# A selective-scan kernel on eight cores: where B is turned, how the states are summed, and how long two PSUM pairs are held

## Chip, cores and metric

One Trainium2 chip, all 8 cores, each on one image of the batch; nothing passes between the cores. The metric is the device time of the slowest core in microseconds (us), lower is better.

## What is computed

`x` is (8, 64, 64, 96). Layer 0 is a group norm, an input projection to 192 channels, a depthwise 3x3 convolution with SiLU, and then a selective scan over the 4096 pixels, in four directions (the two diagonal orders and their reverses). Layer 1 is attention and a quantized feed-forward. The change lies in the scan, cut here to what matters (`ch`: 192 channels, `n`: 16 states, `k`: 4 directions):

```python
x_dbl = einsum('bkdl,kcd->bkcl', xs, x_proj_weight)      # dts, B, C of each time step
delta = softplus(dts @ dt_projs_weight + bias)
def step(h, inp):
    u_t, d_t, B_t, C_t = inp
    h = h * exp(d_t[..., None] * A) + (d_t * u_t)[..., None] * B_t[:, :, None, :]
    return h, einsum('bkdn,bkn->bkd', h, C_t)            # y
y = ys + D * xs                                          # then the four directions are added
```

## The kernel before

The scan is done in 32 chunks of 512 time steps (4 directions, `K_ORDER`, times 8 chunks). A chunk has 12 steps (`STEPS`, L34); step s takes one of 6 groups of 32 channels (`g`) and 8 of the 16 states (`pr`), in the order of groups 4, 5, 0, 1, 2, 3 for `pr` 0 and again for `pr` 1. A step holds 128 partitions (4 states by 32 channels) times 2 states `a`.

What each engine does for one step:

- ScalarE (ACT): `decays` (L699), two exponentials of 128x512, the factor on the old state.
- TensorE (PE): `fill` (L965), 32 matmuls in tiles of 64 rows by 32 columns, each two passes, so 64 matmul records and 64 weight loads; it multiplies `delta*u` by a diagonal layout of B and leaves the drive of the step in two PSUM banks, a bank pair.
- VectorE (DVE): two scans of 128x512 (L1265), which read the drive from the pair.
- GpSimd (POOL): `weigh` (L282), the states times C.
- TensorE again: `sum_states` (L975), which adds the 4 states of a step by a matmul with `gather` (128 rows by 32 columns), one for each `a`, into PSUM bank 6 (groups 0 to 3) or the lower 64 partitions of bank 7 (groups 4 and 5).

Eight banks: pairs 0 to 2 (banks 0 to 5) hold drives, banks 6 and 7 (`Y_BANK`) the sums. Two other things borrow a drive pair once in each chunk: the turn, which transposes `delta*u` of the next chunk (`turn_du`, L947), and the projection for the chunk after next (`project`, L928 and L929). `TAKES` (L38) says which scan each one waits for: the value is the item whose pair the key takes over, and `pair_free` (L909) waits for that item's scan, or, for a pair taken over from the turn or the projection, until ScalarE has read it. `AHEAD` is 3: decays run three steps ahead.

The order on TensorE is written out by hand in `PE_PLAN` (L46). "turn v" and "fill s" and "project v" are as above; "next s" is fill s of the next chunk; "sum b a" sums batch b of four steps of this chunk for state half a; "late a" is the last batch of the chunk before. ScalarE's order is the loop over steps in its `body` (L701 on) with `ACT_AT` and `SAVE_AT`: at step `du` it saves the turned `delta*u` (L662), at 5 it copies the sums out of banks 6 and 7 (`copy_sums`, L673), at `copy` it copies B and C out of the projection (`copy_bc`, L648) and does two softplus (`softplus`, L638) with two table loads, at `bt` it saves the turned B (L655). `decays` of step s waits until the chunk before has summed the batch of s, as it writes over those states. GpSimd also multiplies `delta` by `u` (`times_u`, L506, for the chunk after next, at steps 9 and 10) and adds the sums to the result (`add_sums`, L512 and L515).

B takes a way of its own: `copy_bc` copies it to `bc_raw`; `turn_b` (L931) turns it with 8 matmuls of 16 rows by 64 columns into the upper half of bank 7; `save_bt` copies it back into `bc_raw`; SyncE (SP) stores it in runs of 32 bytes (`store_b`, L388), and loads it back as the diagonal layout (`load_b`, L406). SyncE's queue is in order: `prepare` (L435).

Of the kernel before, what the change touches and what calls it, by code (L numbers as in the profile page):

```python
# [7 lines left out]
ALU = mybir.AluOpType  # L8
ACT = mybir.ActivationFunctionType
AX_X = mybir.AxisListType.X  # L10
P = 128
# [4 lines left out]
T = 512  # L16
# [21 lines left out]
TAKES = {"turn": 0, 3: 1, 4: 2, 5: 3, 6: "turn", "project": 4, 7: 5, 8: 6, 9: 7, 10: 8, 11: "project"}  # L38
# [37 lines left out]
def build(nc, io, out):  # L76
    ctx = ExitStack()
    with ctx:
# [127 lines left out]
        y_st = [cv(T) for _ in range(2)]  # L206
        f_dram = [[nc.dram_tensor("b_runs%d%d" % (par, pr), (FLEN,), F32, kind="Internal").ap() for pr in range(NPR)] for par in range(2)]
# [81 lines left out]
        BT_ROWS = slice(DHI, P)  # L289
# [8 lines left out]
        def steps(h, k):  # L298
            return slice((h * NB + k) * TB, (h * NB + k + 1) * TB)
# [5 lines left out]
        COPIES = (4, 2, 2, 2)  # L305
# [9 lines left out]
        class Chunk:  # L315
# [17 lines left out]
            def b_t(self):  # L333
                return bc_raw[self.r0:self.r0 + TB, 0:P // TB * NB * NS].rearrange("p (h k n) -> p h k n", h=2, n=NS)
# [21 lines left out]
        def _(sp):  # L356
# [22 lines left out]
            def image():  # L379

                def store_c(ch):
                    wait_apart(sp, bc_copied, ch.n(1, 1))
                    if not ch.early:
                        for pr in range(NPR):
                            wait_apart(sp, c_loaded[pr], ch.n(16 * NJ, -16 * NJ))
                    sp.dma_start(c_dram[ch.par], bc_raw[ch.d0 + NS:ch.d0 + 2 * NS, :]).then_inc(bc_stored, 16)

                def store_b(ch, pr):  # L388
# [4 lines left out]
                    for q in range(NQ):  # L393
                        h, r0 = q * QD // TB, q * QD % TB
                        spots = bass.AP(to.tensor, to.offset + q * QD * TROW, [[TROW + RUN, QD], [QRUN, NB], [1, RUN]])
                        sp.dma_start(spots, ch.b_t()[r0:r0 + QD, h, :, pr * RUN:(pr + 1) * RUN]).then_inc(b_written[pr], 16)
# [19 lines left out]
                def spread(ch, dst, first_row, loaded):  # L416
                    wait_apart(sp, bc_stored, ch.n(16, 16))
# [17 lines left out]
                def prepare(nx, then):  # L435
                    store_delta(nx)
                    load_b(nx, 0)
# [4 lines left out]
                    if then:  # L442
                        store_c(then)
                        for pr in range(NPR):
                            store_b(then, pr)
                    load_b(nx, 1)
                    load_c(nx, 1)
                def pre(ch, nx):
# [12 lines left out]
                    for pr in range(NPR):  # L461
                        store_b(nx, pr)
# [25 lines left out]
        def _(pool):  # L488
# [10 lines left out]
            def image():  # L499
# [7 lines left out]
                def add_sums(ch):  # L507
# [3 lines left out]
                    pool.wait_ge(y_copied, y_count(COPIES, ch, COPIES[ch.kk] - 1))  # L511
# [66 lines left out]
        def _(act):  # L578
# [52 lines left out]
            def image():  # L631
# [8 lines left out]
                def copy_bc(ch):  # L640
                    act.wait_ge(pre_filled, ch.n(2, 1))
                    if not ch.first:
                        act.wait_ge(bc_stored, ch.n(16, 0))
                        for written in b_written:
# [3 lines left out]
                    act.activation(bc_raw[r, :], bank(2 * ch.made_in)[r, :], ACT.Copy).then_inc(bc_copied, 1)  # L648

                def save_bt(ch):  # L650
                    act.wait_ge(b_turned, ch.n(1, 1))
                    if not ch.first:
                        for written in b_written:
                            act.wait_ge(written, ch.n(16 * NQ, 0))
                    act.activation(ch.b_t(), bank(Y_BANK + 1)[BT_ROWS, 0:2 * NB * NS].rearrange("p (h k n) -> p h k n", h=2, n=NS), ACT.Copy).then_inc(bt_saved, 1)  # L655

# [6 lines left out]
                def pre(ch, nx):  # L663
# [7 lines left out]
                    save_bt(nx)  # L671
                    decays(ch, 2)
                def copy_sums(ch):  # L673
# [4 lines left out]
                    act.wait_ge(summed, ch.n(3, 3))  # L678
                    if ch.kk == 2:
                        act.activation(lo, bank(Y_BANK), ACT.Copy).then_inc(y_copied, 1)  # L680
                        act.activation(hi, bank(Y_BANK + 1)[0:DHI, :], ACT.Copy).then_inc(y_copied, 1)
                    else:
# [3 lines left out]
                        act.activation(y_st[1][r, :], bank(Y_BANK + 1)[0:DHI, :], ACT.Copy).then_inc(y_copied, 1)  # L686
# [805 lines left out]
```

## Time and profile before

| | |
|---|---|
| median of 3 runs | 1325.8 us (1314.69 to 1337.76) |
| the profiled execution's own time | 1322.21 us |
| its span on the slowest core, 4 | 1320.4 us (others from 1298.9 us) |
| busy: PE, DVE, POOL, ACT | 1141.2, 1084.0, 992.8, 856.4 us |
| mean granted TensorE clock, cores 0 to 7 | 0.930 to 0.941 |

The span holds about 123 us before the first scan, the 32 chunks, and some 200 us behind them (layer norms, attention, feed-forward). Busy time is time in which an engine executes; what the page calls idle before a group is the time in which that engine had nothing running just before one of the group's instructions, with the one that released it. "issue" means that it waited for nothing that the profile shows.

### The profile page before, as it was taken

The page shows a single profiled execution, that of the slowest core. Times are in us where ns is not written, and L with a number is a line of the kernel's source. Part 1 is how long each engine was busy: PE and PEld are TensorE (multiplying, and loading weights), DVE is VectorE, ACT ScalarE, POOL GpSimd, SP SyncE. Part 2 cuts the span into 40 slices and gives each one's busy share as a digit, 9 for nine tenths or more (in the row PEclk, how much of TensorE's full clock was granted, in tenths as well). Part 3 has the DMA queues.
Part 4 walks back from the last instruction along what each step waited for, and adds up shares of the span by engine and source line. Part 5 has one row for each costly group of instructions (what it writes and reads, how often), then busy time and mean ns, then how long its engine had stood idle before and what let it go on. Part 6 is the DMA issues. An engine that isn't in the chain of part 4 may idle for free.

```text
span 1320.4 us, 63362 instructions; the slowest of 8 cores (1298.9 to 1320.4 us)
## 1 busy us (share of the span) xinstructions
PE 1141.2 (86%) x27916; PEld 619.7 (47%) x27916; DVE 1084.0 (82%) x1123; ACT 856.4 (65%) x1325; POOL 992.8 (75%) x580
## 2 busy tenths in 40 slices
PE   6926989999989998888999988999998887799676
PEld 3404545555555554545555544555554444122363
DVE  3782988999989998888899999899899899466366
ACT  3464767777776676667776777677766654488134
POOL 2722888999998898888998888888898798135321
PEclk7966999999999999999999999999999899699855
DMA  5004555455555555554555545555555454000001
GB/s 150 1 0 111 128 153 135 130 150 142 136 150 134 133 138 128 130 129 129 130 145 137 149 129 129 129 145 146 139 151 131 119 148 108 0 1 1 0 1 48
DMA packets 142348, 145.04 MB, mean 110 GB/s; under 512 B 67599, under 2 KB 102032, under 8 KB 142076
## 3 DMA queue, kind: packets, MB, share of 16 engines
q1 hardware_dynamic: 142076, 141.00, 42.0%
q8 instruction: 221, 3.62, 1.2%
q14 instruction: 51, 0.42, 0.1%
HBM read 122.57 MB, written 18.35 MB: 107 GB/s over the span
## 4 chain that ended last, share of the span: by engine, by line
PE 55%; DVE 17%; issue 16%; POOL 6%; ACT 3%; SPq 1%; DMA 1%; POOLq 0%; DVEq 0%; ACTq 0%
PE ps L965 24%; DVE arena L1265 13%; PE ps L975 13%; PE ps L928 5%; PE ps L929 4%; PE ps L939 2%; POOL arena L282 2%; POOL arena L540 1%; ACT arena L699 1%; PE ps L1139 1%; DVE arena L268 1%; POOL arena L574 1%; DVE u_hi L1249 1%; PE ps L888 1%; PE ps L947 1%
## 5 line engine op out<-in xcount | busy, mean ns | idle before, releaser
L1265 DVE TENSOR_TENSOR_SCAN arena<-arena,ps 128x512 f32<-128x512 f32 x768 | 909.9, 1252 | 114.4 <-PE ps L965 111.1
L282 POOL TENSOR_TENSOR arena<-arena 128x1024 f32<-128x1024 f32 x384 | 759.4, 1992 | 106.5 <-DVE arena L1265 104.4
L965 PE MATMUL ps<-arena 64*32 64x128 f32 x24576 | 486.3, 282 | 97.6 <-issue 61.7
L699 ACT ACTIVATE arena<-arena,expA 128x512 f32<-128x512 f32 x768 | 485.1, 713 | 106.7 <-PE ps L975 100.8
L965 PEld LDWEIGHTS ps<-arena 64*32 64x32 f32 x24576 | 369.8, 106 | 342.9 <-issue 338.3
L975 PE MATMUL ps<-arena,gather 128*32 128x512 f32 x1536 | 270.8, 619 | 9.4 <-POOL arena L282 7.4
L662 ACT ACTIVATE arena<-ps 128x256 f32<-128x256 f32 x64 | 31.3, 491 | 123.4 <-PE ps L947 123.2
L928 PE MATMUL ps<-u_lo,xw_lo 128*128 128x512 f32 x128 | 75.0, 669 | 25.5 <-DVEq L150 25.4
L975 PEld LDWEIGHTS ps<-arena,gather 128*32 128x32 f32 x1536 | 45.9, 109 | 95.8 <-issue 81.9
L506 POOL TENSOR_TENSOR arena<-arena,u_hi 128x512 f32<-128x512 f32 x32 | 41.0, 1280 | 40.5 <-ACT arena L638 40.5
L929 PE MATMUL ps<-u_hi,xw_hi 128*128 128x512 f32 x128 | 67.6, 610 | 0.0
L574 POOL TENSOR_TENSOR arena<-arena 128x512 f32<-128x512 f32 x16 | 32.5, 2059 | 26.9 <-ACT arena L605 26.9
L545 POOL TENSOR_TENSOR arena<-arena,power 128x4 f32<-128x4 f32 x8 | 8.1, 1011 | 50.8 <-DVE arena L1314 50.8
L638 ACT ACTIVATE arena<-ps,dtb 128x512 f32<-128x512 f32 x64 | 42.0, 686 | 5.7 <-PE ps L929 5.3
L550 POOL TENSOR_TENSOR arena<-arena,power 128x4 f32<-128x4 f32 (+1 forms) x12 | 16.6, 1382 | 37.4 <-DVE arena L1353 37.3
L638 ACT ACT_TABLE_LOAD x32 | 41.1, 1283 | 1.3 <-DMA delta_rows<-arena 0.7
L699 ACT ACT_TABLE_LOAD x32 | 41.1, 1283 | 0.6
L506 POOL TENSOR_TENSOR arena<-arena,u_lo 128x512 f32<-128x512 f32 x32 | 41.3, 1289 | 0.0
L929 PEld LDWEIGHTS ps<-u_hi,xw_hi 128*128 128x128 f32 x128 | 25.4, 198 | 32.7 <-issue 32.7
L655 ACT ACTIVATE arena<-ps 64x128 f32<-64x128 f32 x32 | 8.8, 274 | 48.2 <-PE ps L939 48.1
L928 PEld LDWEIGHTS ps<-u_lo,xw_lo 128*128 128x128 f32 x128 | 20.0, 194 | 41.6 <-issue 41.6
L904 PE MATMUL ps<-arena 96*128 96x512 f32 x90 | 38.8, 592 | 0.0
(157 smaller groups left out, 950.0 us busy)
## 6 DMA issues: line engine op xcount, KB each, us to landing
arena<-delta_rows SPq DMA_DIRECT2D x384, 128.0 KB, 3.2
arena<-b_runs SPq DMA_DIRECT2D x256, 128.0 KB
arena<-c_rows SPq DMA_DIRECT2D x256, 128.0 KB, 3.2
delta_rows<-arena SPq DMA_DIRECT2D x32, 256.0 KB, 3.0
delta_rows<-arena SPq DMA_DIRECT2D x32, 128.0 KB, 3.8
b_runs<-arena SPq DMA_DIRECT2D x256, 4.0 KB, 2.0
b_runs<-arena SPq DMA_DIRECT2D x4, 512.0 KB, 5.6
arena<-in_x SPq DMA_DIRECT2D x4, 384.0 KB, 7.0
```

What stands on the lines that cost most here:

```text
L282: return eng.tensor_tensor(ch.weighed(s)[:, :, flip], ch.span(s)[:, :, flip], c_row[:, :, flip], ALU.mult)
L506: pool.tensor_tensor(by_block(du[v]), in_time(t_l[v]), in_time(u_lo[:, ch.dir, cols] if v else u_hi[:, cols]), ALU.mult).then_inc(du_done, 1)
L574: pool.tensor_tensor(acc_lo[:, c, :], acc_lo[:, c, :], product[:, m % NSLOT, :], ALU.add).then_inc(added, 1)
L638: act.activation(t_l[v], bank(2 * ch.made_in + v), ACT.Softplus, bias=dtb[:, 1 - v, ch.k:ch.k + 1]).then_inc(delta_done, 1)
L662: act.activation(du_t[ch.par][:, :, d], bank(2 * ch.turned_in + v)[:, 0:NB * w].rearrange("p (k d) -> p k d", d=w), ACT.Copy).then_inc(dut ...
L699: act.activation(ch.span(s, a), delta_rep[:, g, :], ACT.Exp, scale=expA[:, ch.k, i:i + 1]).then_inc(decay_ready, 1)
L904: mm = pe.matmul(bank(c).rearrange("p (r w) -> p r w", w=W), wconv[:, t, :], xT_img[:, c * ROWS + dy:c * ROWS + dy + ROWS, dx:dx + W], sta ...
L928: pe.matmul(bank(2 * ch.made_in + v), xw_lo[:, ch.k, out], u_lo[:, ch.dir, cols], start=True, stop=False)
L929: pe.matmul(bank(2 * ch.made_in + v), xw_hi[:, ch.k, out], u_hi[:, cols], start=False, stop=True).then_inc(pre_filled, 1)
L965: mm = pe.matmul(to, du_t[ch.par][rows, k, g * CW:(g + 1) * CW], spots[rows, j, :, :], start=True, stop=True)
L975: mm = pe.matmul(bank(bk)[row:row + CW, :], gather[:, :], ch.weighed(s, a), start=(s == first_step(g) and a == 0), stop=(s == last_step(la ...
L1265: dve.tensor_tensor_scan(ch.span(s, a)[:, flip], ch.span(s, a)[:, flip], driven[:, :, a][:, flip], before, ALU.mult, ALU.add).then_inc(sca ...
```

## The change

B is turned inside the bank pair of the turn, on all 128 partitions, at "turn 0" of the chunk just ahead of its use, and saved by ScalarE at step 1 to a buffer of its own, one for even and one for odd chunks; `bc_raw` is kept in blocks of time so that one transpose takes 128 columns, and C is stored with two DMAs that undo that order. The states are summed in two batches of six steps in place of three of four. Groups 4 and 5 go to bank 7 in two halves of time: the first 256 columns to partitions 0 to 63, the last 256 to partitions 64 to 127, so each of their matmuls becomes two of 256 columns. The turn keeps its pair until fill 5 (before: fill 6); the projection takes the pair of step 3 and keeps it until fill 9 (before: of step 4, until fill 11). The orders of TensorE, ScalarE, GpSimd and SyncE follow.

```diff
-TAKES = {"turn": 0, 3: 1, 4: 2, 5: 3, 6: "turn", "project": 4, 7: 5, 8: 6, 9: 7, 10: 8, 11: "project"}
+TAKES = {"turn": 0, 3: 1, 4: 2, 5: "turn", "project": 3, 6: 4, 7: 5, 8: 6, 9: "project", 10: 7, 11: 8}
 TAKES_BEFORE = {0: 9, 1: 10, 2: 11}
-ACT_AT = {"du": 2, "copy": 8, "bt": 9}
-POOL_AT = {"times_u": (9, 10)}
-PE_PLAN = ("turn 0", "late 0", "fill 3", "turn 1", "fill 4", "late 1", "fill 5", "fill 6", "project 0", "fill 7", "project 1",
-           "fill 8", "sum 0 0", "fill 9", "turn_b", "fill 10", "sum 0 1", "fill 11", "sum 1 0", "next 0", "sum 1 1", "next 1", "next 2")
+ACT_AT = {"du": 1, "copy": 6}
+POOL_AT = {"times_u": (8, 9)}
+PE_PLAN = ("turn 0", "turn 1", "fill 3", "late 0", "fill 4", "fill 5", "late 1", "project 0", "fill 6", "project 1", "fill 7",
+           "fill 8", "fill 9", "sum 0 0", "fill 10", "sum 0 1", "fill 11", "next 0", "next 1", "next 2")
...
+        b_cols = [cv(NB * NS).rearrange("p (k n) -> p k n", n=NS) for _ in range(2)]
...
+        def b_turn(ch):
+            return bank(Y_BANK + 1 if ch.first else 2 * ch.turned_in)[:, NB * DHI:NB * DHI + NB * NS]
...
-        COPIES = (4, 2, 2, 2)
+        COPIES = (5, 3, 3, 3)
+        Y_HI = [(slice(h * DHI, (h + 1) * DHI), slice(h * T // 2, (h + 1) * T // 2)) for h in range(2)]
...
-                    sp.dma_start(c_dram[ch.par], bc_raw[ch.d0 + NS:ch.d0 + 2 * NS, :]).then_inc(bc_stored, 16)
+                    for h in range(HALVES):
+                        sp.dma_start(c_dram[ch.par][:, h * NB * TB:(h + 1) * NB * TB].rearrange("n (k t) -> n k t", t=TB),
+                                     by_block(bc_raw[ch.d0 + NS:ch.d0 + 2 * NS, :])[:, h, :, :]).then_inc(bc_stored, 16)
...
                 def prepare(nx, then):
                     store_delta(nx)
+                    for pr in range(NPR):
+                        store_b(nx, pr)
                     load_b(nx, 0)
...
                         store_c(then)
-                        for pr in range(NPR):
-                            store_b(then, pr)
...
                 def save_bt(ch):
                     act.wait_ge(b_turned, ch.n(1, 1))
                     if not ch.first:
+                        act.wait_ge(du_turned, ch.n(2, 1))
+                    if not ch.early:
                         for written in b_written:
-                            act.wait_ge(written, ch.n(16 * NQ, 0))
+                            act.wait_ge(written, ch.n(16 * NQ, -16 * NQ))
...
+                    act.activation(b_cols[ch.par], b_turn(ch).rearrange("p (k n) -> p k n", n=NS), ACT.Copy).then_inc(bt_saved, 1)
...
-                        act.activation(y_st[1][r, :], bank(Y_BANK + 1)[0:DHI, :], ACT.Copy).then_inc(y_copied, 1)
+                        for rows, cols in Y_HI:
+                            act.activation(y_st[1][r, cols], bank(Y_BANK + 1)[rows, cols], ACT.Copy).then_inc(y_copied, 1)
...
                 def decays(ch, s):
-                        act.wait_ge(summed, ch.n(3, s // 4 - 2))
+                        act.wait_ge(summed, ch.n(NPR, pr + 1 - NPR))
...
                     elif taken == "turn" and nx:
+                        wait_apart(pe, bt_saved, nx.n(1, 1))
                         wait_apart(pe, dut_saved, nx.n(2, 2))
...
                 def turn_b(ch):
                     wait_apart(pe, bc_copied, ch.n(1, 1))
-                    if not ch.first:
-                        wait_apart(pe, bt_saved, ch.n(1, 0))
                     r = slice(ch.d0, ch.d0 + NS)
-                    for h in range(2):
-                        for k in range(NB):
-                            at = (h * NB + k) * NS
-                            mm = pe.matmul(bank(Y_BANK + 1)[BT_ROWS, at:at + NS], bc_raw[r, steps(h, k)], ident[r, r], start=True, stop=True)
+                    for k in range(NB):
+                        mm = pe.transpose(b_turn(ch)[:, k * NS:(k + 1) * NS], bc_raw[r, k * P:(k + 1) * P], ident[r, r])
...
                 def sum_states(ch, batch, a):
-                    wait_weighed(lambda eng, *w: eng.wait_ge(*w), pe, ch, 4 * batch + 3)
-                    for s in range(4 * batch, 4 * batch + 4):
+                    wait_weighed(lambda eng, *w: eng.wait_ge(*w), pe, ch, NG * batch + NG - 1)
+                    def gather_rows(out, moving, s, g):
+                        return pe.matmul(out, gather[:, :], moving, start=(s == first_step(g) and a == 0), stop=(s == last_step(lambda p, q: q == g) and a == 1))
+                    for s in range(NG * batch, NG * batch + NG):
                         g = STEPS[s][1]
+                        if g < NG - 2:
+                            mm = gather_rows(bank(Y_BANK)[CW * g:CW * (g + 1), :], ch.weighed(s, a), s, g)
+                        else:
+                            for rows, cols in Y_HI:
+                                row = rows.start + CW * (g - (NG - 2))
+                                mm = gather_rows(bank(Y_BANK + 1)[row:row + CW, cols], ch.weighed(s, a)[:, cols], s, g)
```

## Rows read from the trace of the kernel before

**Rows 1.** The page, parts 1 and 4: busy time, and the chain that ended last.
```profile
PE 1141.2 (86%) x27916; PEld 619.7 (47%) x27916; DVE 1084.0 (82%) x1123; ACT 856.4 (65%) x1325; POOL 992.8 (75%) x580
...
PE ps L965 24%; DVE arena L1265 13%; PE ps L975 13%; PE ps L928 5%; PE ps L929 4%; PE ps L939 2%; POOL arena L282 2%; POOL arena L540 1%; ACT arena L699 1%; PE ps L1139 1%; DVE arena L268 1%; POOL arena L574 1%; DVE u_hi L1249 1%; PE ps L888 1%; PE ps L947 1%
```
**Rows 2.** Groups by line and shape, 155.5 to 1094.1 us: busy, mean ns | idle before.
```profile
L1265 DVE TENSOR_TENSOR_SCAN arena<-arena,ps 128x512 f32<-128x512 f32 x721 | 855.4, 1253 | 84.3 <-PE ps L965 83.2
L282 POOL TENSOR_TENSOR arena<-arena 128x1024 f32<-128x1024 f32 x360 | 711.8, 1992 | 98.3 <-DVE arena L1265 96.2
...
L965 PE MATMUL ps<-arena 64*32 64x128 f32 x23040 | 453.3, 281 | 79.5 <-issue 59.2 <-DVE arena L1265 18.5
...
L975 PE MATMUL ps<-arena,gather 128*32 128x512 f32 x1448 | 254.8, 616 | 5.8 <-POOL arena L282 3.8 <-issue 2.0
```
**Rows 3.** Timeline of DVE, the chunk whose first scan starts at 659.7 us.
```profile
658.57 22.43 DVE L1265 TENSOR_TENSOR_SCAN arena<-arena,ps 128x512 f32<-128x512 f32 x19
681.53 4.79 DVE L1265 TENSOR_TENSOR_SCAN arena<-arena,ps 128x512 f32<-128x512 f32 x4 [0.52 <-PE ps L965]
686.64 4.79 DVE L1265 TENSOR_TENSOR_SCAN arena<-arena,ps 128x512 f32<-128x512 f32 x4 [0.32 <-PE ps L965]
```
**Rows 4.** Timeline of PE in the same chunk: start, duration, work.
```profile
664.60 1.18 PE L965 MATMUL ps<-arena 64*32 64x128 f32 x64 [0.32 <-DVE arena L1265]
665.71 0.66 PE L947 MATMUL ps<-ident,arena 128*128 128x128 f32 x4
...
669.29 2.23 PE L965 MATMUL ps<-arena 64*32 64x128 f32 x128 [0.15 <-DVE arena L1265]
...
675.38 1.13 PE L928 MATMUL ps<-u_lo,xw_lo 128*128 128x512 f32 x2
...
677.29 1.20 PE L965 MATMUL ps<-arena 64*32 64x128 f32 x64
678.42 1.91 PE L975 MATMUL ps<-arena,gather 128*32 128x512 f32 x8
680.26 1.20 PE L965 MATMUL ps<-arena 64*32 64x128 f32 x64
681.38 1.10 PE L939 MATMUL ps<-ident,arena 16*64 16x16 f32 x16
682.41 1.20 PE L965 MATMUL ps<-arena 64*32 64x128 f32 x64
...
686.50 1.06 PE L975 MATMUL ps<-arena,gather 128*32 128x512 f32 x8
687.50 1.19 PE L965 MATMUL ps<-arena 64*32 64x128 f32 x64
```
**Rows 5.** Waits of all engines, 155.5 to 1094.1 us: total us, times, longest.
```profile
DVE arena L1265 <- PE ps L965: 83.2, 117, 2.2
...
PE ps L965 <- issue: 59.2, 66, 2.2
```
**Rows 6.** Timeline of ACT in the chunk of rows 3.
```profile
670.58 0.57 ACT L680 ACTIVATE u_lo<-ps 128x512 f32<-128x512 f32 x1
...
671.79 3.79 ACT L699 ACTIVATE arena<-arena,expA 128x512 f32<-128x512 f32 x6
675.49 0.57 ACT L648 ACTIVATE arena<-ps 32x512 f32<-32x512 f32 x1
...
677.37 1.26 ACT L638 ACTIVATE arena<-ps,dtb 128x512 f32<-128x512 f32 x2
678.65 1.28 ACT L699 ACT_TABLE_LOAD   x1
```
**Rows 7.** Timeline of SP's queue in the same chunk.
```profile
670.70 2.75 SPq L414 DMA_DIRECT2D arena<-b_runs  x4
```
**Rows 8.** Timeline of PE in two other chunks: pauses inside a fill.
```profile
538.56 1.12 PE L965 MATMUL ps<-arena 64*32 64x128 f32 x52 [1.26 <-issue]
...
571.64 0.46 PE L965 MATMUL ps<-arena 64*32 64x128 f32 x15 [1.51 <-issue]
```
**Rows 9.** DMA queues, 155.5 to 1094.1 us: packets, MB, share of 16 engines.
```profile
q8 instruction: 202, 3.31, 1.6%
```

More of the change, by code:

```diff
@@ L702, in body @@
                     for s in range(NSTEP):
-                        for v in range(2):
-                            if nx and s == ACT_AT["du"]:
+                        if nx and s == ACT_AT["du"]:
+                            save_bt(nx)
+                            for v in range(2):
                                 save_du(nx, v)
@@ L709, in body @@
                             begin_softplus(then)
-                        if then and s == ACT_AT["bt"]:
-                            save_bt(then)
                         if s + AHEAD < NSTEP:
@@ L970, in sum_states @@
                         pe.wait_ge(y_copied, y_count(COPIES, previous(ch), COPIES[previous(ch).kk]))
-                    wait_weighed(lambda eng, *w: eng.wait_ge(*w), pe, ch, 4 * batch + 3)
-                    for s in range(4 * batch, 4 * batch + 4):
+                    wait_weighed(lambda eng, *w: eng.wait_ge(*w), pe, ch, NG * batch + NG - 1)
+                    def gather_rows(out, moving, s, g):
+                        return pe.matmul(out, gather[:, :], moving, start=(s == first_step(g) and a == 0), stop=(s == last_step(lambda p, q: q == g) and a == 1))
+                    for s in range(NG * batch, NG * batch + NG):
                         g = STEPS[s][1]
-                        bk, row = (Y_BANK, CW * g) if g < 4 else (Y_BANK + 1, CW * (g - 4))
-                        mm = pe.matmul(bank(bk)[row:row + CW, :], gather[:, :], ch.weighed(s, a),
-                                       start=(s == first_step(g) and a == 0), stop=(s == last_step(lambda p, q: q == g) and a == 1))
+                        if g < NG - 2:
+                            mm = gather_rows(bank(Y_BANK)[CW * g:CW * (g + 1), :], ch.weighed(s, a), s, g)
+                        else:
+                            for rows, cols in Y_HI:
+                                row = rows.start + CW * (g - (NG - 2))
+                                mm = gather_rows(bank(Y_BANK + 1)[row:row + CW, cols], ch.weighed(s, a)[:, cols], s, g)
                     if a == 1:
@@ L987, in pre @@
                     fill(ch, 1)
-                    turn_b(nx)
                     fill(ch, 2)
@@ L1000, in body @@
                         elif what == "late" and not ch.first:
-                            sum_states(before, 2, *at)
+                            sum_states(before, NPR - 1, *at)
                         elif what == "turn" and nx:
@@ L1004, in body @@
                                 pair_free(ch, what)
+                                turn_b(nx)
                             turn_du(nx, *at)
@@ L1009, in body @@
                             project(then, *at)
-                        elif what == "turn_b" and then:
-                            turn_b(then)
                         elif what == "next" and nx:
@@ L1272, in add_last @@
                     lo, hi, u0, u1, r = y_parts(ch)
[L1273 removed]
+                    dve.wait_ge(summed, ch.n(NPR, NPR))
                     dve.wait_ge(y_copied, y_count(COPIES, ch, 0))
                     dve.tensor_tensor(lo, bank(Y_BANK), lo, ALU.add).then_inc(y_saved, 1)
[L1276 removed]
+                    for rows, cols in Y_HI:
+                        dve.tensor_tensor(hi[:, cols], bank(Y_BANK + 1)[rows, cols], hi[:, cols], ALU.add).then_inc(y_saved, 1)
                 chunks(dve, body, pre)
```

32 lines of the change are left out of this document (9 added, 23 removed).

## The prediction

> **What bounds the kernel now.** I read the page first, then groups, waits and timelines of the stretch that holds the chunks. On the page DVE is busy for 82% and PE for 86% of the span, and in the chain that ended last PE's fills (L965, 24%) and sums (L975, 13%) stand beside DVE's scans (L1265, 13%) [rows 1]: two engines take turns in setting the end. The groups say how. From 155.5 to 1094.1 us DVE ran 721 scans, 30.0 chunks of 24, so a chunk takes 31.3 us. DVE idled 84.3 us of that before scans, 83.2 us of it for PE's fills [rows 2], [rows 5]; that is 2.8 us a chunk. Nothing else holds DVE: while unheld it starts a scan every 1.175 us (19 in 22.43 us, the last one's tail of 0.08 us taken off) [rows 3], which makes 28.2 us for a chunk. A DVE wait is never made good, since DVE has no slack. So the stage lies between 28.2 us a chunk and whatever PE allows.
>
> The 2.8 us have two parts. The chunk at 659.7 us is a clean one: its waits are 0.52 us before step 9 and 0.32 us before step 11 [rows 3], and with what was left over it took 29.3 us. The waits stand where PE has to do a fill after each scan with only two pairs in turn, and something long lies between the fills: a sum of 1.84 us (start to next start, 678.42 to 680.26), a projection of 1.91 us (675.38 to 677.29), turn_b of 1.03 us (681.38 to 682.41) [rows 4]. The other 2.0 us a chunk come from pauses within PE's own stream, shown as waits for "issue": 59.2 us in 66 pauses [rows 5], of 1.26 and 1.51 us in the middle of a fill in the two chunks shown [rows 8]. They are absent in the clean chunk. In the same stretch the instruction queue moved 202 packets with 3.31 MB [rows 9], 16 KB each, 6.7 a chunk; PE's stream is the large one, so I take the pauses for PE waiting for its instructions.
>
> **The change, priced on PE.** A fill costs 1.13 us before other work (677.29 to 678.42), 1.04 us before another fill (two take 2.23 us, one 1.19), and can start 0.15 us behind the scan that frees its pair (row at 669.29) [rows 4]. A sum over four column groups of 32 costs 1.00 us (686.50 to 687.50); one that uses only two of them for two rounds costs 1.84 us [rows 4], so a further round of 512 columns is 0.84 us. In the new batch of six the four half-matmuls of groups 4 and 5 go to four different column groups, a round of 256 columns, and groups 0 to 3 make a round of 512. No row shows a 256-column round here. Below, it can cost nothing; above, it costs 0.84 us for each pair that doesn't overlap, 1.7 us with no overlap at all. I take half a round, 0.42 us, since overlap of four groups and cost by columns are what both sum rows show: 1.42 us for each sum. A chunk had 2 of 1.84 and 4 of 1.00 us, 7.7 us; it will have 4 of 1.42, 5.7 us. turn_b falls from 16 matmul records in 1.03 us to 4 transposes; four larger ones take 0.66 us [rows 4], so I take 0.3 us (0.1 to 0.66), saving 0.7 us, and it moves to where PE is idle, between scans 0 and 1. PE has 2.7 us less to do per chunk.
>
> **The new order, stepped.** Time runs from the chunk's first scan; scan step s is due at 2.35 s and frees its pair for a start at 2.35 s + 2.58. Turn 0 with turn_b and turn 1 fill 2.85 to about 4.3, all done before fill 3 may start; their reads by ACT (three copies) end near 5, and fill 5 waits for them much later. Fill 3 starts at 4.93, late 0 at 6.06, fill 4 at 7.48 (scan 2 allows 7.28), fill 5 at 8.52, late 1 at 9.65, project 0 at 11.07 (scan 3 allows 9.63), fill 6 at 12.98, project 1 at 14.11, fill 7 at 16.02. Fill 7 ends at 17.21, its scan starts at 17.28 and was due at 16.45: 0.8 us late. From fill 3 to fill 7 PE is never idle; that is the new critical piece, and what is late next is PE itself. Fill 8 ends at 18.25 (due 19.63). Fill 9 waits until ACT has read the projection: late 1 ends at 11.1, then ACT does decays 6 and 7 (0.63 us an exponential [rows 6], 2.5 us), the sums' copies (two of 0.5 to 0.6, the second now split into two of some 0.35: 1.25 us), decays 8 (1.26), the copy of B and C (0.57), a table load (1.28) and two softplus (1.26) [rows 6], to 19.2. So fill 9 ends at 20.5 against 21.98 due. Then sum 0 0, fill 10 (ends 23.1, due 24.3), sum 0 1 (ends 24.5), fill 11 (ends 25.7, due 26.7), next 0 (26.8, due 29.0). The two-way sums and turn_b that made the late fills 9 and 11 are gone, with 1.0 to 1.4 us of slack in their place. Decays 9 come after the second table load, 21.1 against 21.98; in the first direction copy_sums does two more copies (1.1 us), which takes 0.2 us a chunk there, 1.5 us in all. GpSimd has twelve products that start 1.95 us apart, two of times_u and two adds of some 1.3 us each, 28.5 us; it stays under the period, and late 0 comes 2 us after its last product.
>
> A chunk without pauses is then 28.2 + 0.83 = 29.0 us, 0.3 us less than the clean one now.
>
> **SyncE.** store_b (eight DMAs) and store_delta now go ahead of load_b(next, 0), which will be issued near 14 us in place of 11 [rows 7]; its four issues take 2.75 us [rows 7], and next 0 needs the data at 25.7, so 9 us are left for landing. Behind it stand the loads of delta, which wait for decays 7, 9 and 11 anyway. The C store becomes two DMAs of 256-byte pieces, some 0.5 us of queue; its data is needed 15 us later. Cover gone, each us there would be a us on the chunk. I cost them at nothing.
>
> **The pauses.** They decide. Now some hit where PE has slack; in the new order the piece from 4.9 to 17.2 us takes each in full. Bounds: none a chunk (the clean one), or 2.0 us as now. They come where fills crowd: now fills 3 to 6 stand in 6.9 us (664.60 to 671.52) [rows 4], 552 records of matmuls and loads with the small work, 80 per us. In the new order the densest 7 us hold fills 3 to 5 and two sums, 448 records, 63 per us, and the turn leaves PE nearly idle for 3 us ahead of it. I take 1.25 us within the piece, and 0.25 us for pauses longer than the slack behind it.
>
> The Trainium skill, page "Runtime: NRT & Kernel Launch", section "Instruction fetch mechanics", says that an engine refills in blocks of 16 KiB while it runs and that crossing into a new block is mostly hidden. By that the pauses would be no cost before or after. The packet size agrees [rows 9]; the 59.2 us do not.
>
> **Sum.** 29.0 + 1.25 + 0.25 = 30.5 us against 31.3 in the profiled execution, 0.8 us a chunk over 31 chunks: 25 us. The prologue is a draw (turn_b 0.7 us shorter, one more DMA issue ahead of B). At the end the last two sums cost 0.42 us more each and DVE adds one more operation: +1 us; the copies in the first direction are within the rounding. The execution's own time is 1322.2 us, of which 1320.4 is span: 1322.2 - 25 + 1 = 1298. The median of the three runs is 3.6 us above the profiled one, so this is 2.1% under it.
>
> **Rivals.**
> - *The pauses are as long as now and all exposed.* For: PE's instruction count hardly changes, and its new critical piece is unbroken. Against: the lower density. 29.0 + 2.0 + 0.25 = 31.25 us: 1322 us.
> - *The pauses nearly vanish.* For: the clean chunks. Against: 6.7 refills a chunk remain, and fills 4 and 5 still touch. 29.1 us: 2.2 us x 31 = 68 less, 1255 us. The page of the Trainium skill named above speaks for this one.
> - *ACT becomes late.* Decays 6 now wait for late 1, and the softplus stands before decays 9, with 0.9 us to spare. If ACT is 1.5 us slower than stepped, 0.6 to 1.0 us return each chunk: 1298 + 25 = 1323 us.
> - *Slower: the halves don't overlap.* Place: late 0 and late 1, both in the unbroken piece. If the four half-matmuls run one behind the other a sum costs 1.00 + 4 x 0.42 = 2.7 us, 1.27 more, twice: 2.55 us x 31 = 79 us: 1377 us. It decides from a sum of 1.8 us on, where the gain of 25 us is gone; at 2.25 us the kernel is 2% slower. Against: the rows of sums show both two and four groups side by side.
> - *That the two borrowed pairs don't come back earlier* can be, where fill 9 waits for ACT: then its wait is seen, but fill 11's is gone; within the forecast.
>
> **How the numbers follow.** Chances: forecast 0.42, pauses as now 0.20, pauses vanish 0.17, ACT late 0.13, halves serial 0.08. The forecast's own range is 1284 to 1312 us (pauses of 1.0 to 1.9 us). Time can be told from no change by about 2%, 1299.3 to 1352.3 us. The forecast stands just at that edge, so 0.24 of its 0.42 counts as faster and 0.18 as same. Pauses as now: 0.02 faster, 0.17 same, 0.01 slower; ACT late: 0.03, 0.09, 0.01; halves serial: 0, 0.01, 0.07. With 0.17 for pauses that vanish this makes faster 0.46, same 0.45, slower 0.09. The range, 1262 to 1330 us, leaves about 0.08 to a full loss of pauses below, and 0.1 above.
>
> **What would show it.** In the changed kernel: sums of six steps at 1.4 us; DVE waits no longer before steps 9 and 11 but before 6 and 7 (0.8 us a chunk without pauses); clean chunks of 29.0 us; PE with no waits for DVE between fill 3 and fill 7; waits for issue at 40 to 50 us over the stage; fill 9 waiting for ACT near 19 us. I am wrong if a sum takes over 1.8 us, if DVE waits on ACT for decays, or if the waits for issue stay at 59 us or go to nothing.

## The result, and the profile after

The changed kernel is slower: 1355.5 us in the median of four runs against 1327.7 us for the kernel before on the same chip, a ratio of 1.023 (95% interval 1.018 to 1.027). On another chip it was 1.019 (1.013 to 1.025). I had forecast 1298 us, 2.1% faster.

The groups by line and shape, from the first scan of the second chunk to that of the last (busy, mean ns | idle before), to be read beside [rows 2]:

```profile
L1263 DVE TENSOR_TENSOR_SCAN arena<-arena,ps 128x512 f32<-128x512 f32 x721 | 857.1, 1255 | 111.8 <-PE ps L960 105.5 <-ACT arena L698 4.0 <-issue 0.2
...
L960 PE MATMUL ps<-arena 64*32 64x128 f32 x23054 | 456.8, 287 | 159.4 <-issue 92.1 <-ACT arena L636 52.8 <-DVE arena L1263 13.4
...
L968 PE MATMUL ps<-arena,gather 128*32 128x512 f32 x960 | 139.0, 643 | 0.0
L968 PE MATMUL ps<-arena,gather 128*32 128x256 f32 x960 | 87.3, 433 | 1.5 <-issue 1.4
```

The same scans take 967.7 us in place of 938.6, 32.3 us a chunk in place of 31.3. DVE's own work is unchanged (857 us); it waits 111.8 us in place of 84.3. TensorE did get less to do: its sums are busy for 226 us in place of 255. But it waits 92.1 us for "issue" in place of 59.2, and 52.8 us for ACT's softplus. What TensorE saved it did not pass on.

The same stretch as windows: length, busy us of PE, PEld, DVE, ACT, POOL (with counts), then granted clock, DMA share and GB/s. First the kernel before, then the changed one:

```profile
155.50:1094.10 938.60, 852.56 (x25424) 478.70 (x25416) 854.28 (x721) 657.81 (x1033) 837.01 (x463) 0.98 0.54 136
```
```profile
155.00:1122.70 967.70, 800.83 (x25566) 489.04 (x25571) 855.88 (x721) 660.29 (x1063) 837.95 (x463) 0.94 0.53 132
```

The number behind POOL's count is one that the prediction did not use: the granted clock, which fell from 0.98 to 0.94. The timeline of PE in one chunk (its first scan starts at 741.1 us) shows what that does, beside [rows 4]:

```profile
742.85 1.34 PE L960 MATMUL ps<-arena 64*32 64x128 f32 x42 [0.87 <-issue]
744.12 0.60 PE L934 MATMUL ps<-ident,arena 16*128 16x16 f32 x4
744.65 1.73 PE L942 MATMUL ps<-ident,arena 64*128 64x64 f32 x8
746.32 1.96 PE L960 MATMUL ps<-arena 64*32 64x128 f32 x64
748.20 2.33 PE L968 MATMUL ps<-arena,gather 128*32 128x256 f32 x16
750.46 2.22 PE L960 MATMUL ps<-arena 64*32 64x128 f32 x128
752.61 1.50 PE L968 MATMUL ps<-arena,gather 128*32 128x256 f32 x16
754.04 1.13 PE L927 MATMUL ps<-u_lo,xw_lo 128*128 128x512 f32 x2
...
755.96 1.19 PE L960 MATMUL ps<-arena 64*32 64x128 f32 x64
757.08 1.12 PE L927 MATMUL ps<-u_lo,xw_lo 128*128 128x512 f32 x2
...
762.88 1.18 PE L960 MATMUL ps<-arena 64*32 64x128 f32 x64 [1.76 <-ACT arena L636]
```

From the turn on (744.1) everything is stretched: fill 3 takes 1.96 us where a fill takes 1.19, late 0 takes 2.33 us where late 1, the same work, takes 1.50. By fill 4 and 5 (750.5) it is over. The windows give the clock (us, PE busy, PEclk, DMA share, GB/s), first in the kernel before, from the first scan of the chunk of rows 3 on, then in the changed one:

```profile
659.70:663.70 4.00, 3.77 (x148) 1.00 0.42 102
```
```profile
741.00:743.00 2.00, 0.81 (x32) 1.00 0.28 70
743.00:745.00 2.00, 2.00 (x49) 0.53 0.80 186
741.00:745.00 4.00, 2.81 (x71) 0.76 0.54 128
745.00:752.00 7.00, 7.00 (x186) 0.65 0.44 140
752.00:756.00 4.00, 4.00 (x75) 1.00 0.11 9
```

From shortly after 743 us until shortly before 750 TensorE ran at its lower level, 1.2 in place of 2.4 GHz. In the 2 us ahead of that it had been busy for 0.81 us; the kernel before is busy for 3.77 of the first 4 us of its chunk and keeps its clock. DVE in the same chunk of the changed kernel:

```profile
751.73 4.79 DVE L1263 TENSOR_TENSOR_SCAN arena<-arena,ps 128x512 f32<-128x512 f32 x4 [0.90 <-PE ps L960]
757.22 2.45 DVE L1263 TENSOR_TENSOR_SCAN arena<-arena,ps 128x512 f32<-128x512 f32 x2 [0.69 <-PE ps L960]
760.26 13.00 DVE L1263 TENSOR_TENSOR_SCAN arena<-arena,ps 128x512 f32<-128x512 f32 x11 [0.60 <-PE ps L960]
```

The 0.90 us before step 4 come from late 0 and fill 3 at half clock; 0.69 and 0.60 us before steps 6 and 7 are the end of the unbroken piece from fill 3 to fill 7 that the prediction had stepped.

The next table has the same numbers from the records of all eight cores of each profiled execution (chunks 2 to 31, means over cores). "Falls" are stretches at the lower clock, counted per core; "pauses" are gaps over 0.3 us between the starts of two matmuls inside a fill; "DVE waits" are gaps between scans. The executions were on different chips, on which the kernel before took 1312 to 1328 us: by an estimate that alone is up to some 0.4 us a chunk, so small differences between groups of runs are read from the ratios below and not from this table. The profiled execution of e7 was one of its slow ones (1322.8 us, where the median of the fast ones is 1312.4); e15 is the same kernel.

| kernel | us a chunk | DVE waits | falls, us at low clock in the stage | pauses, us a chunk |
|---|---|---|---|---|
| before | 30.8 | 2.4 | 4.6, 16 | 2.4 |
| changed | 31.7 | 3.2 | 24, 102 | 3.3 |
| e0_change | 31.5 | 3.0 | 22, 92 | 3.3 |
| e1_warm | 31.0 | 2.6 | 6.4, 22 | 1.8 |
| e12_warm_once | 31.3 | 2.9 | 8.3, 30 | 2.8 |
| e2_late0_first | 31.0 | 2.7 | 17, 70 | 3.4 |
| e3_old_pairs | 30.7 | 2.2 | 15, 73 | 4.0 |
| e4_sums_of_four | 30.3 | 2.0 | 9.1, 32 | 2.6 |
| e5_four_project_late | 30.6 | 2.3 | 9.6, 35 | 2.9 |
| e6_project_late | 31.5 | 3.1 | 21, 88 | 3.6 |
| e7_turn_only | 30.6 | 2.2 | 4.6, 17 | 3.0 |
| e8_sums_ahead | 30.5 | 2.1 | 8.8, 33 | 2.7 |
| e9_old_pairs_warm | 30.3 | 1.9 | 2.4, 9 | 2.5 |
| e10_sums_behind | 30.2 | 1.8 | 1.6, 6 | 2.7 |
| e11_new_pairs_behind | 30.4 | 2.1 | 6.6, 23 | 2.8 |
| e13, as e10 | 29.9 | 1.6 | 1.4, 5 | 2.5 |
| e14, as e11 | 30.2 | 1.9 | 5.6, 19 | 2.7 |
| e15, as e7 | 30.1 | 1.7 | 3.4, 12 | 2.4 |

The changed kernel's own chunks differ. Over its eight cores 78 of the 240 chunks had no time at the low clock, and they took 30.8 us on average; the 162 with more than 1 us of it took 32.1. In the same kernel's second profile (e0) the two were 30.9 and 31.8 us. Pauses do not make the difference: from 4 to 18 us of the chunk those with the low clock had fewer (0.5 us against 1.2), and elsewhere as many.

### The profile page after: what moved, and what is told of

It is laid out like the page before. It is cut to its first block and busy times, and to the rows that moved or that the text cites. A ratio compares the mean times of both kernels' runs of the same rounds, so it can differ in the third digit from the quotient of the medians.

```text
span 1353.7 us, 63681 instructions; the slowest of 8 cores (1320.5 to 1353.7 us)
## 1 busy us (share of the span) xinstructions
PE 1081.1 (80%) x28044; PEld 625.6 (46%) x28044; DVE 1086.0 (80%) x1124; ACT 858.7 (63%) x1356; POOL 992.9 (73%) x580
## 5 line engine op out<-in xcount | busy, mean ns | idle before, releaser
L960 PEld LDWEIGHTS ps<-arena 64*32 64x32 f32 x24576 | 381.0, 108 | 376.8 <-issue 372.5
L968 PE MATMUL ps<-arena,gather 128*32 128x256 f32 (+1 forms) x2048 | 218.2, 543 | 9.3 <-issue 4.7
L968 PEld LDWEIGHTS ps<-arena,gather 128*32 128x32 f32 x2048 | 58.3, 117 | 73.4 <-issue 46.6
L653 ACT ACTIVATE arena<-ps 128x64 f32<-128x64 f32 x32 | 7.1, 222 | 93.7 <-PE ps L934 93.7
L942 PE MATMUL ps<-ident,arena 64*128 64x64 f32 (+1 forms) x256 | 42.0, 306 | 0.0
```

Of the source, the lines that this page charges most:

```text
L942: mm = pe.transpose(bank(2 * ch.turned_in + v)[:, k * w:(k + 1) * w], du[v][r, k * P:(k + 1) * P], ident[r, r])
L960: mm = pe.matmul(to, du_t[ch.par][rows, k, g * CW:(g + 1) * CW], spots[rows, j, :, :], start=True, stop=True)
L968: return pe.matmul(out, gather[:, :], moving, start=(s == first_step(g) and a == 0), stop=(s == last_step(lambda p, q: q == g) and a == 1))
```

## The experiments

All kernels compute the whole result. Ratios are to the kernel before on the same chip, with 95% intervals. Four groups share a chip each: e1 to e4; e0 and e5 to e7; e8 to e11; e12 to e15. The times in us that are forecast for e1 to e4 start from the chip of the result, where the kernel before took 1327.7 us; on theirs it took 1315.9, so these forecasts are read as ratios. The diffs are cut to the lines that carry the point, with "..." where lines are left out.

**e0_change**: the changed kernel on the chip of e5 to e7.

> The changed kernel itself, for its ratio on this chip: every theory expects about 1.02 (1.015 to 1.027) of the kernel before.

Measured 1.019 (1.013 to 1.025), 22 falls.

**e1_warm** and **e12_warm_once** add work that keeps TensorE busy between next 0 and the turn; e12 has `WARM = (2,)`.

```diff
+WARM = (1, 2)
                     pair = ch.drive_in(s)
+                    if s in WARM and not ch.first:
+                        pe.matmul(bank(2 * pair), ident[:, :], xw_lo[:, 0:2, :], start=True, stop=True)
```

> The changed kernel plus one full-size matmul (128x128 by 512 columns, about 0.96 us) into the pair of fills 1 and 2, just ahead of each; the fill overwrites it. It adds 1.9 us of TensorE work to each chunk, in the place where TensorE waits. Theory (clock): the changed kernel is slow because TensorE has little to do from next 1 to the turn, its granted clock falls to half there (24 times on a core over the chunks, 4.6 in the kernel before) and fill 3 and late 0 run at 1.96 and 1.7 to 2.3 us; then the falls near the turn go (fewer than 10 a core) and the time is 1325 to 1340 us against 1355. Rival (instruction pauses): nothing gets better, since the pauses stay at 3.3 us a chunk; 1355 us or more. Rival (held pairs): no change, 1350 to 1360 us.

> The changed kernel (0.019 to 0.023 over the kernel before) plus one full-size matmul of 0.96 us ahead of fill 2 alone; ahead of fills 1 and 2 it came to 1.012. Theory (clock): most of the falls near the turn go with it (under 12 a core in place of 22 to 24), and the ratio is 1.005 to 1.014, since less work is added. Rival (added work matters as much as the falls): the falls stay over 15 and the ratio is 1.015 or more.

Measured e1: 1.012 (1.003 to 1.020), where 1325 to 1340 us is 0.998 to 1.009; e12: 1.017 (1.012 to 1.022), where I had 1.005 to 1.014. Both gained less than the clock theory gave. The falls went as forecast, to 6.4 and 8.3 a core, and late 0 went back to full speed. The timeline of PE in a chunk of e1, turn, fill 3, late 0:

```profile
697.05 1.05 PE L943 MATMUL ps<-ident,arena 64*128 64x64 f32 x8
698.14 1.18 PE L963 MATMUL ps<-arena 64*32 64x128 f32 x64
699.25 1.50 PE L971 MATMUL ps<-arena,gather 128*32 128x256 f32 x16
```

So most of the falls do come from the thin stretch ahead of the turn, and e1's ratio is below the changed kernel's (1.019 and 1.023) with 1.9 us more for TensorE to do, though the intervals still touch. But the loss did not go with the falls: the piece from fill 3's start to fill 7's end lasted 13.9 us on average in e0 (14.0 in the first profile), 13.9 in e12 and 13.6 in e1. The pauses moved: from 0 to 4 us of the chunk they went from 1.7 to 1.0 (e12) and 0.2 us (e1), from 4 to 18 us from 0.7 to 1.2 and 1.0. Taking the falls out in this way, with work added, is worth 0.1 to 0.25 us (e12) or 0.3 to 0.5 us (e1) a chunk by the ratios. The intervals of e12 and e0 overlap almost wholly, so by time alone e12's gain is not shown.

**e2_late0_first**

```diff
-PE_PLAN = ("turn 0", "turn 1", "fill 3", "late 0", "fill 4", ...
+PE_PLAN = ("turn 0", "turn 1", "late 0", "fill 3", "fill 4", ...
```

> Only the TensorE order changes: late 0 stands ahead of fill 3, behind turn 1, as in the kernel before it stood ahead of fill 3. No work is added. Theory (clock): the idle time of TensorE moves from one place to another and is hardly shorter; late 0 ends near 5.8 us and fill 3 is 0.9 us later at the same slack; falls of the clock drop somewhat (15 to 25 a core), 1345 to 1356 us. Rival (unbroken piece): with 1.4 us of work moved ahead of fill 3 the piece from fill 3 to fill 7 starves less, fill 4 is no longer late, and 0.5 to 0.9 us a chunk come back: 1330 to 1340 us.

Measured 1.013 (1.009 to 1.018), with 17 falls. As ratios the clock theory gave 1.013 to 1.021 and the rival 1.002 to 1.009: the measured one lies at the lower edge of the first. Its 1332 us lie within the rival's 1330 to 1340 only because this chip is the faster one. DVE's wait before step 4 (0.7 us a chunk) is gone and one of 1.0 us before step 3 has come; that before step 6 fell from 1.0 to 0.7.

**e3_old_pairs**: B's turn and the sums of six stay, the rest is as before.

```diff
-TAKES = {"turn": 0, 3: 1, 4: 2, 5: "turn", "project": 3, 6: 4, 7: 5, 8: 6, 9: "project", 10: 7, 11: 8}
+TAKES = {"turn": 0, 3: 1, 4: 2, 5: 3, 6: "turn", "project": 4, 7: 5, 8: 6, 9: 7, 10: 8, 11: "project"}
...
-ACT_AT = {"du": 1, "copy": 6}
-POOL_AT = {"times_u": (8, 9)}
...
+ACT_AT = {"du": 2, "copy": 8}
+POOL_AT = {"times_u": (9, 10)}
+PE_PLAN = ("turn 0", "late 0", "fill 3", "turn 1", "fill 4", "late 1", "fill 5", "fill 6", "project 0", "fill 7", "project 1",
+           "fill 8", "sum 0 0", "fill 9", "fill 10", "sum 0 1", "fill 11", "next 0", "next 1", "next 2")
```

> B turned in the turn's bank and the sums of six steps stay; which scan frees which pair, the steps at which ScalarE and GpSimd do their extra work, and the order of fills, turns and projections are those of the kernel before. Theory (clock): next 0 to next 2 and the turn still stand without sums between them, so the falls stay near 20 a core and the time stays above the kernel before: 1335 to 1355 us. Rival (held pairs and the unbroken piece are the cause): the time drops below the kernel before, as TensorE has 2.7 us less to do a chunk: 1290 to 1320 us.

Measured 0.997 (0.994 to 1.001), with 15 falls and 73 us at the low clock. Fifteen falls and yet as fast as before: the clock theory had it at 1335 us or more, a ratio of 1.006, and the rival at 0.972 to 0.994. So falls by themselves do not put a kernel above the one before; that takes the new pairs with their order too. They are not free in e3 either: its chunks without time at the low clock took 30.1 us (121 of 240), those with more than 1 us of it 31.3 (118). **e9_old_pairs_warm** is e3 with the matmuls of e1.

> The kernel with the old pairs and the sums of six (ratio 0.997, 15 falls a core), plus one full-size matmul of 0.96 us ahead of each of fills 1 and 2, overwritten by the fill. Theory (clock): its falls of the clock cost it 0.4 to 0.8 us a chunk; they go to under 6 a core and the ratio is 0.975 to 0.990, although TensorE does 1.9 us more a chunk. Rival: the saved 2.7 us of TensorE work was what made it as fast as before, and 1.9 us of it is spent again: ratio 1.00 or more.

Measured 0.990 (0.979 to 1.000) with 2.4 falls: at the edge of what the clock theory gave, and too wide to tell from e3.

**e4_sums_of_four**: the new pairs stay, the sums are three batches of four, each group one matmul of 512 columns.

```diff
+BATCH = 4
+NBATCH = NSTEP // BATCH
...
-        COPIES = (5, 3, 3, 3)
-        Y_HI = [(slice(h * DHI, (h + 1) * DHI), slice(h * T // 2, (h + 1) * T // 2)) for h in range(2)]
+        COPIES = (4, 2, 2, 2)
+        Y_HI = [(slice(0, DHI), slice(0, T))]
...
-                    for s in range(NG * batch, NG * batch + NG):
+                    for s in range(BATCH * batch, BATCH * batch + BATCH):
...
-... "fill 11", "next 0", "next 1", "next 2"
+... "fill 11", "sum 1 0", "next 0", "sum 1 1", "next 1", "next 2"
```

> B in the turn's bank and the new pairs stay; the sums are three batches of four steps again, in full width, with the first two parts of the last-but-one batch between next 0 and next 2 as in the kernel before. Theory (clock): the sums between the fills of the next chunk keep TensorE busy there, falls go back to under 10 a core, and late 0 and late 1 cost 1.0 us in place of 1.4 to 2.3: 1300 to 1325 us. Rival (held pairs): the pairs stay as in the change, so it stays slow: 1345 us or more.

Measured 0.996 (0.992 to 1.000), 9 falls, inside the clock theory's 0.979 to 0.998: beside the new pairs the six-step batches cost 2.3% of the kernel (1.019 to 0.996, on two chips), though TensorE does more in e4 (818 us busy in its stage in place of 801). The timeline of PE in a chunk of e4, from fills 4 and 5 to fill 6; the sum here is late 1, 1.07 us in place of 1.50:

```profile
439.62 2.22 PE L962 MATMUL ps<-arena 64*32 64x128 f32 x128
441.77 1.07 PE L970 MATMUL ps<-arena,gather 128*32 128x512 f32 x8
442.76 1.13 PE L929 MATMUL ps<-u_lo,xw_lo 128*128 128x512 f32 x2
443.73 1.02 PE L930 MATMUL ps<-u_hi,xw_hi 128*128 128x512 f32 x2
444.68 1.19 PE L962 MATMUL ps<-arena 64*32 64x128 f32 x64
```

Two such sums stand in the piece from fill 3 to fill 7, which lasted 13.1 us in place of 13.9 to 14.0, and 2 x 0.42 us is about that. Other things moved too: late 0 and fill 3 lost less to the clock, and the pauses between 4 and 18 us rose from 0.7 to 1.1 us. DVE's waits before steps 3 to 7 went from 2.5 to 1.6 us a chunk. A second tie goes with the batches. `decays` of steps 6 and 7 wait until the sum over these steps is done, which with sums of six is late 1: on average they started 13.1 us into the chunk in e0, 0.1 us behind late 1's end, and at 7.5 us in e4, and the softplus that fill 9 waits for ended at 21.7 in place of 17.7 us.

**e5_four_project_late** (on e4) and **e6_project_late** (on the changed kernel) move project 1.

```diff
-... "project 0", "fill 6", "project 1", "fill 7", "fill 8"
+... "project 0", "fill 6", "fill 7", "project 1", "fill 8"
```

> The kernel with sums of four (B in the turn's bank, new pairs) and project 1 moved from ahead of fill 7 to behind it. Theory: the wait of 0.58 us that DVE has before step 7 in every chunk is PE's unbroken piece at its end, so it goes (0.1 us or less is left there), nothing takes its place since fill 8 keeps its slack, and the time is 0.5 us x 31 = 16 us under that kernel: a ratio of 0.983 to 0.988 to the kernel before. Rival: softplus and fill 9 come 1.2 us later and DVE waits before step 9 or for decays 9 by as much: ratio 0.995 to 1.000.

> The changed kernel with only project 1 moved from ahead of fill 7 to behind it. Theory: the end of the unbroken piece is worth 0.5 us a chunk here too, and the falls of the clock stay near 24 a core: ratio 1.008 to 1.014. Rival (the piece only moves its loss): step 6 or 9 takes up the 0.58 us, ratio 1.018 or more.

Measured e5: 0.994 (0.989 to 0.998); e6: 1.021 (1.014 to 1.027). My theory missed in both, and in e6 its rival (1.018 or more) holds. The wait of 0.58 us before step 7 went to nothing, and others took its place: in e5 that before step 6 went from 0.65 to 1.07 us, in e6 that before step 9 from 0.18 to 0.6. In e6 the piece lost its project 1 and fill 7 ended at 17.3 in place of 19.1 us, but the softplus ended at 21.8 us as before (21.7), and with it fill 9 (23.6, before 23.4) and scan 9 (24.1 in both): late 1, then ScalarE's chain of some 8.7 us, then fill 9 is a second path that is full in the changed kernel. This is why a single wait taken off this loop did not come back as time there.

**e7_turn_only** is e4 with the pairs, steps and order of e3 and the sums "sum 1 0" and "sum 1 1" kept ahead of next 0 and next 1: of the change only B's new way is left. **e15_turn_only_again** is the same kernel.

> B turned in the turn's bank alone: sums of four steps in full width, pairs, steps and TensorE order of the kernel before (without its turn_b between fills 9 and 10). Theory: 1.0 us less of TensorE work stands between fills 9 and 10, the two sums stay between the fills of the next chunk, so the clock falls stay under 10 a core and DVE's waits before steps 9 to 11 shrink by some 0.3 us a chunk: ratio 0.988 to 0.996. Rival (B's way is the cost: later turn, stores ahead of the loads of B): ratio 1.00 or more, with fills waiting for B or for the turn.

> B's turn alone with the sums where the kernel before has them, as timed before at 0.992 (0.988 to 0.996): 0.988 to 0.996 again, and 0.004 to 0.010 above the one with the sums moved behind, if the place of the sums is what gains.

Measured 0.992 (0.988 to 0.996), and 0.984 (0.978 to 0.989) on another chip: this part of the change is a gain on both, the second time a larger one than I had expected (0.988 to 0.996).

**e8_sums_ahead**, **e10_sums_behind** and **e13_sums_behind_again** move two sums in e7.

```diff
-... "fill 11", "sum 1 0", "next 0", "sum 1 1", "next 1", "next 2"
+... "fill 11", "sum 1 0", "sum 1 1", "next 0", "next 1", "next 2"      (e8)
+... "fill 11", "next 0", "sum 1 0", "next 1", "sum 1 1", "next 2"      (e10, e13)
```

> The kernel with B's turn alone (ratio 0.992), with one thing moved: both parts of the second batch of sums stand ahead of next 0, not one ahead of next 0 and one ahead of next 1. The work and the pairs are the same. Theory (clock): next 0 to next 2 and the turn then follow each other with TensorE half idle, as in the change, so its clock falls 12 or more times a core in place of 4.6, mostly within 8 us of the chunk's first scan, and the ratio rises to 1.00 to 1.015. Rival (the clock is not set by this place): falls stay under 7, and only a slightly later next 0 is seen, ratio 0.990 to 0.998.

> The kernel with B's turn alone, with the two parts of the second batch of sums one place later each: behind next 0 and behind next 1. Theory (clock): TensorE is busy nearer to the turn, falls stay at 4.6 a core or fewer; fill 11 and next 0 come one sum earlier: ratio 0.985 to 0.993. Rival (next 2 gets late): it waits behind a sum when its pair comes free, DVE waits before step 2: ratio 0.995 or more.

> B's turn alone with the second batch of sums behind next 0 and next 1, as timed before at 0.980 (0.972 to 0.988): 0.978 to 0.988 again.

Measured e8: 0.989 (0.979 to 0.999), falls 8.8; e10: 0.980 (0.972 to 0.988), falls 1.6; e13: 0.984 (0.979 to 0.989), falls 1.4. The place of the sums does move the falls, from 1.4 to 8.8 a core, though fewer than the 12 that the theory gave, and the time hardly shows it: e8 was forecast at 1.00 or more, and e13 and e15, on one chip, are the same (0.984 both), where I had expected e15 to be 0.004 to 0.010 above. The sums behind the fills bring no gain that was measured.

**e11_new_pairs_behind** and **e14_new_pairs_behind_again** are e13 with the pairs, steps and order of the change.

> The fastest kernel so far (B's turn alone, the second batch of sums behind next 0 and next 1, ratio 0.980) with the pairs, the steps of ScalarE and GpSimd and the TensorE order of the change. Both have sums of four and few falls of the clock, so this prices the held pairs and the order with the clock out of it. Theory (pairs and order are worth little once the clock is kept): falls under 5 a core, ratio 0.976 to 0.987, with DVE's waits before step 6 and 7 in place of 8 and 9. Rival (the unbroken piece from fill 3 to fill 7 costs by itself): ratio 0.990 or more.

> The same with the pairs, steps and order of the change, as timed before at 0.993 (0.989 to 0.996): if the held pairs and the order cost by themselves, it stays 0.004 or more above the one with the old pairs on the same chip; if they don't, the two agree within 0.003.

Measured 0.993 (0.989 to 0.996) and, beside e13 on one chip, 0.995 (0.991 to 0.999) against 0.984 (0.979 to 0.989). By both forecasts the held pairs and the order cost by themselves: with few falls in either (5.6 and 1.4), the new pairs with their order cost 1.1%. The waits of all engines in the two stages (us, times, longest), e13 and then e14:

```profile
PE ps L962 <- issue: 63.3, 86, 2.7
DVE arena L1265 <- PE ps L962: 54.7, 96, 1.6
```
```profile
PE ps L962 <- issue: 70.7, 75, 2.8
DVE arena L1265 <- PE ps L962: 67.2, 89, 3.3
```

## Why the prediction was wrong, step by step

**Right.** DVE's waits for fills are what the stage has over its floor, and a good part of them moved to where the steps by hand put them, before steps 6 and 7 (1.0 and 0.6 us a chunk with pauses and falls; 0.8 us together was forecast for a clean one). A six-step sum was stepped at 1.42 us from start to start; late 1 takes 1.43 (752.61 to 754.04). Turning B takes 0.35 to 0.55 us in place of 1.03. Fill 9 waits for ACT, 52.8 us over the stage. B's new way with its stores ahead costs nothing that shows; by itself it gains. The halves run side by side, so the rival that had the slow outcome was the wrong one, though slower is what came.

**The step that failed is the one headed "The pauses. They decide".** It put 1.25 us of pauses into the piece from fill 3 to fill 7 and 0.25 us behind it, and counted the nearly idle stretch ahead of fill 3 only as a help. No term of the sum was for the clock: it stood at nothing. Forecast were 30.5 us a chunk; the mean over the cores was 31.7, and 32.3 on the slowest. Waits for "issue" were to be 40 to 50 us over the stage, with a stay at 59 named as a sign of being wrong; they rose to 92.1.

- *The pauses and the clock.* Pauses did become rarer inside the piece (0.7 us a chunk from 4 to 18 us in place of 1.7). But with fill 11 and next 0 to 2 crowded together they moved there, 1.7 us from 0 to 4 us in place of 0.3. DVE has slack there, so they cost little by themselves; they thinned out TensorE, and its clock fell 22 to 24 times a core in place of 4.6. Late 0 took 1.9 us on average where the sum had 1.42, and fill 3 took 1.7 where a fill takes 1.2, in the one place without slack.
- *The size of the clock's part.* For an estimate, take the 240 chunks of a profile and fit a chunk's length by a constant, its time at the low clock, and its pauses from 0 to 4, from 4 to 18 and from 18 us on. In the changed kernel (two profiles) the fit puts 1.1 to 1.3 us a chunk down to the low clock and 0.9 to 1.2 us to the pauses, and leaves 29.1 to 29.4 us; in the kernel before the three are 0.2, 1.4 and 29.2 us. By it the clean chunk (29.0) and the pauses (1.5) of the sum were near, and the missing term is the clock. A fit is not an experiment, though: e12 and e1, which take most of the falls out and add work, gave back only 0.1 to 0.5 us a chunk, with more pauses in the piece.
- *The piece, counted.* The sum had 4.93 us to fill 3's start and 13.5 us from there to fill 7's end; they were 5.3 and 14.0. Counted from scan start to scan start, DVE lost 2.8 us up to step 7 where the sum had 2.1, and 0.6 us before steps 9 to 11 where it had 0.25. ScalarE's softplus was stepped to end at 19.2 us and ended at 21.8, since late 1 ended at 13.2 in place of 11.1: of the rival that had ScalarE late the first link came true, but DVE itself waited for decays for 4.0 us in the whole stage.

The sum compared 31.3 us, of the slowest of eight cores, with steps and pauses from that same core. The mean of the eight cores was 30.8 us, so the two bases differ by 0.5 us a chunk; this does not turn the sign, as the change made every core slower (on average 31.7 us; the eight cores lie between 31.3 and 32.3 after it, between 30.4 and 31.3 before).

**What the change's parts are worth.** B's turn: 0.8 to 1.6% faster (e7, e15). The new pairs and order: 1.1% slower on top of sums of four (e14 against e13, one chip), 2.2% on top of sums of six (e0 against e3, two chips). The sums of six with halves: 2.3% slower on top of the new pairs (e0 against e4, two chips), 0.5 to 1.3% with the old (e3 against e7 and e15, on different chips). So either of the last two alone costs about 1%, and together they cost more than one by one. They share one place. The six-step sums save TensorE 2 us a chunk near steps 9 to 11 and next 0 to 2, put 0.84 us into late 0 and late 1, and tie ScalarE to late 1; the new pairs let the projection in ahead of fill 6 and so make both late sums and the projection one unbroken run with five fills. The prediction had the lengths in its clean chunk, and missed what TensorE's emptier stretch ahead of them does to its clock and to where the pauses fall.

**Still open.** How the 2.3% of the six-step sums divides between their length in the piece, the falls and ScalarE's tie to late 1: they went together in e4. The fit above, used on e4, puts 0.5 us a chunk to the low clock and leaves 28.3 us, so that 0.9 to 1.2 us would be length, 0.6 to 0.9 us clock, and 0.4 to 0.7 us taken back by pauses; no run separates them. The warm kernels remove falls only by adding work. Sums of six without B's new way were not tried, since B's old place in bank 7 is taken by their halves.

Best kernels: e13 and e15, 0.984 of the kernel before, beat both it and the change. They are B's new way alone, with the sums moved (e13) or where they were (e15).

## What to carry to other kernels

Write down, for the engine that is nearly the bound, where in the loop it has no slack; here 2.7 us a chunk saved elsewhere on TensorE brought nothing, and 0.84 us moved in, with the stalls around it, cost more than it saved. When a change makes TensorE idle in one place, look at the granted clock of the next thing that it does. Look also for the second path that is as full as the first, as ScalarE's chain behind late 1 was: a wait taken off one of them shows up on the other. And forecasts in microseconds hold for one chip; take ratios to the kernel before.

## What was not expected of the hardware

The pauses come at fixed places of TensorE's own stream. Number the matmul and weight-load records of a core from its first one, and every gap over 0.5 us inside a fill, 514 on the eight cores of the kernel before and 597 after the change, stands at one of two neighbouring places in each 256 records, the same two in every core and kernel. In the stage of the kernel before TensorE has 25,424 matmul and 25,416 load records, together 199 times 256, and the instruction queue moved 202 packets of 16 KB [rows 9]: one refill for each 256. The Trainium skill, page "Runtime: NRT & Kernel Launch", section "Instruction fetch mechanics", has blocks of 256 instructions, which agrees, and calls the crossing mostly hidden, which does not hold here: 59.2 us [rows 5], and 92.1 us after the change, were waits for "issue" ahead of fills. Not every refill shows as a pause: there were 66 and 79 such waits.
